# Final LayerNorm of an AdaLN layer: 1/std and bias by a power on GpSimd, gates two blocks behind, first and last block in halves

**Trace summary.** The page is one execution under the profiler, slowest core; times in us unless marked ns, Lnnn a source line. Parts: engine busy times, 40 slices in busy tenths (PEclk is TensorE's granted clock), DMA queues, the critical chain, the costliest instruction groups (busy, mean ns, idle before and its releaser), DMA issues.

```text
span 798.1 us, 18303 instructions
## 1 busy us (share of the span) xinstructions
PE 706.5 (89%) x6366; PEld 546.1 (68%) x6366; DVE 550.9 (69%) x1279; ACT 351.2 (44%) x694; POOL 417.5 (52%) x517
## 2 busy tenths in 40 slices
PE   4999999999998998869889999999999999999800
PEld 3466566665646564748768899988999898899700
DVE  6895687878786878877677555577655557655467
ACT  4444646454545453315444333345333335333245
POOL 1255247465564646575464565556555556555513
PEclk9999999999999999979999999999999999999955
DMA  8215072332322232538666333235332233332388
GB/s 293 79 54 164 1 228 78 123 115 85 105 87 74 89 100 88 193 94 285 188 190 188 53 53 51 49 51 144 53 53 47 47 51 41 55 53 47 86 256 178
DMA packets 72126, 85.13 MB, mean 107 GB/s; under 512 B 16248, under 2 KB 61576, under 8 KB 71952
## 3 DMA queue, kind: packets, MB, share of 16 engines
q1 hardware_dynamic: 45888, 44.12, 17.7%
q0 software_dynamic: 15600, 25.18, 16.7%
q10 hardware_dynamic: 10592, 15.25, 5.9%
HBM read 50.83 MB, written 33.69 MB: 106 GB/s over the span
## 4 chain that ended last, share of the span: by engine, by line
PE 50%; DVE 22%; issue 10%; ACT 8%; DMA 4%; POOL 3%; ACTq 1%; DVEq 1%; SPq 0%; POOLq 0%
PE bank L298 15%; PE bank L299 15%; PE bank L300 15%; DVE r_sb L1101 2%; DMA moe_sum<-y_w,idcur 2%; PE bank L1875 2%; DVE weight_pool L1300 2%; DMA xm<-expert_lists 1%; POOL x L552 1%; DVE newton L1044 1%; DVE fin_st L1520 1%; DVE front_pool L1300 1%; DVE rT L1106 1%; DVE sq L1411 1%; DVE newton L1042 1%
## 5 line engine op out<-in xcount | busy, mean ns | idle before, releaser
L923 ACT ACTIVATE r_sb<-bank,b1c 128x256 f32<-128x256 f32 x288 | 119.3, 473 | 226.6 <-PE bank L300 221.3
L662 POOL DMA_INDIRECT moe_sum<-y_w,idcur x72 | 118.9, 1651 | 159.8 <-DVE y_w L1421 132.3
L298 PE MATMUL bank<-xmT,weight_pool 128*128 128x256 f16 x400 | 110.1, 275 | 2.7 <-DVE xmT L1404 2.2
L298 PE MATMUL bank<-weight_pool,sq 128*128 128x256 f16 x400 | 109.8, 274 | 2.8 <-DVE sq L1413 2.7
L299 PE MATMUL bank<-xmT,weight_pool 128*128 128x256 f16 x400 | 110.1, 275 | 0.0
L300 PE MATMUL bank<-xmT,weight_pool 128*128 128x256 f16 x400 | 110.1, 275 | 0.0
L299 PE MATMUL bank<-weight_pool,sq 128*128 128x256 f16 x400 | 109.8, 274 | 0.0
L300 PE MATMUL bank<-weight_pool,sq 128*128 128x256 f16 x400 | 109.8, 274 | 0.0
L1413 DVE TENSOR_TENSOR sq<-r_sb,sq 128x512 f16<-128x512 f32 x144 | 103.0, 715 | 5.0
L1411 DVE CAST sq<-r_sb 128x512 f16<-128x512 f32 x144 | 66.1, 459 | 57.0 <-ACT r_sb L923 54.4
L1421 DVE SCALAR_TENSOR_TENSOR y_w<-bank,wcur,b2w 128x256 f32<-128x256 f32 x72 | 31.4, 477 | 83.7 <-PE bank L300 78.9
(11 more groups left out here) (269 smaller groups left out, 1803.1 us busy)
## 6 DMA issues: line engine op xcount, KB each, us to landing
xm<-expert_lists SPq DMA_DIRECT2D x37, 256.0 KB, 3.0
front_pool<-in_x SPq DMA_DIRECT2D x16, 512.0 KB, 3.7
mixer_w<-in_W1T ACTq DMA_DIRECT2D x4, 1024.0 KB, 4.9
mixer_w<-in_W2T ACTq DMA_DIRECT2D x4, 1024.0 KB, 8.1
out_x<-tmp POOLq DMA_DIRECT2D x7, 512.0 KB, 3.7
moe_sum<-h2x SPq DMA_DIRECT2D x7, 512.0 KB, 4.4
weight_pool<-in_W1T ACTq DMA_DIRECT2D x3, 1024.0 KB, 5.8
weight_pool<-in_W2T ACTq DMA_DIRECT2D x3, 1024.0 KB, 9.7
```

The costliest lines, as they stand in the source:

```text
L298: pe.matmul(ps, sh, mh, start=first, stop=False)
L662: pool.indirect_dma_start(out=moe_acc, out_offset=bass.IndirectOffsetOnAxis(ap=idcur[:, j:j + 1], axis=0), in_=y_w[:, j, :], in_offset=Non ...
L923: act.activation(hf[:, c, :], bank[c // 2][:, (c % 2) * T:(c % 2 + 1) * T], ACT.Relu, bias=b1c[:, e * KF + c:e * KF + c + 1], scale=1 / WS)\
```

**Old kernel.**

| what | value |
|---|---|
| median of 3 runs (lowest, highest) | 800.13 us (797.22, 801.23) |
| profiled execution, its span | 799.83 us, 798.1 us |
| last expert rows issued, first load issued | 758.12 us, 762.04 us |
| first statistics, end of the last VectorE work | 765.59 us, 794.45 us |
| gates of blocks 2, 3, 4 start at | 777.24, 780.23, 783.22 us |
| VectorE busy in the stretch 775 to 780 us | 4.97 of 5.00 us |
| DMA share and rate in 775 to 780 us | 1.02, 184 GB/s |
| last store's queue instruction ends | 794.87 us |

**Computes.**

```python
x = L0_attn_hidden_states                          # (8, 512, 256) f32
mod = (_silu(L0_c) @ L0_wmod).reshape(8, 6, 1, -1)
sa, ca, ga, sb, cb, gb = (mod[:, i] for i in range(6))
ga = (2 * (ga >= 0) - 1) * jnp.maximum(jnp.abs(ga), 0.25)
gb = (2 * (gb >= 0) - 1) * jnp.maximum(jnp.abs(gb), 0.25)
h = _layernorm(x) * (1 + ca) + sa
x = x + ga * _L0_attn_ref(h, ...)                  # gated convolution mixer
h = _layernorm(x) * (1 + cb) + sb
x = x + gb * _L0_ffn_ref(h, ...)

def _L0_ffn_ref(tgt, Wr, br, W1, b1, W2, b2, gamma, beta):
    logits = einsum("bsd,ed->bse", tgt, Wr) + br
    top_v, top_i = jax.lax.top_k(logits, 2)        # 2 of 8 experts
    ...
    tgt2 = ...                                     # weighted sum of the two experts
    return _layer_norm(tgt + tgt2, gamma, beta)
```

**Modification.** 1/std is no longer sqrt on ScalarE and reciprocal on VectorE. GpSimd adds eps, negates the mean, raises variance + eps to the power -0.5 and multiplies for the bias: four operations of 128x4 per block, issued ahead of the accumulating store of three blocks earlier. VectorE keeps statistics and gates, and a gate now comes two blocks after the statistics (LAG = 2) instead of one. Block 0 is loaded in two halves, and VectorE starts after the first. Block 7 is gated and added in halves, and its waits on ScalarE are per row group.

```diff
--- before.py
+++ after.py
@@ -232,6 +232,8 @@
         fin_g = hT_all[:, 0:2 * NB * D].bitcast(F32).rearrange("p (b d) -> p b d", b=NB)
         eps_col = sb("eps_col", [P, 1])
         fin_std = sb("fin_std", [P, NB, SUB])
+        fin_nmean = sb("fin_nmean", [P, NB, SUB])
+        fin_half = sb("fin_half", [P, SUB])
         fin_rstd = sb("fin_rstd", [P, NB, SUB])
         fin_nbias = sb("fin_nbias", [P, NB, SUB])
         fin_st = sb("fin_st", [P, NB, SUB, 6])
@@ -251,7 +253,7 @@
         payload scattered base_ready table_step tables_ready filled meta_step xm_loaded
         meta_loaded xmT_ps xmT_hi xmT_lo w_conv w_ready b2_loaded l1_ps hf_done hm_hi hm_lo y_ps
         meta_used wcur_done b2_scaled b2w_done yw_done acc_added rows_added wait_passed
-        x1b_done x6_loaded fin_x6 fin_x7 out_stored early_filled row0_step acc_filled fin_g_loaded fin_step fin_sqrt fin_recip fin_norm fin_ready fin_mul
+        x1b_done x6_loaded fin_x6 fin_x7 out_stored early_filled row0_step acc_filled fin_g_loaded fin_half_loaded fin_step fin_scale fin_norm fin_ready fin_mul
         out_added
         """.split()
         S = {n: sem(n) for n in names}
@@ -478,7 +480,11 @@
             wait_alone(sp, S["xm_loaded"], total * 16 + 16)
 
             sp.wait_ge(S["acc_added"], total * (16 * TS) + 16 * TS)
-            for b in range(NB):
+            half = slice(0, SUB // 2)
+            sp.dma_start(fin_v[0][:, half, :], fin_rows(moe_acc, 0)[:, half, :]).then_inc(S["fin_half_loaded"], 16)
+            half = slice(SUB // 2, SUB)
+            sp.dma_start(fin_v[0][:, half, :], fin_rows(moe_acc, 0)[:, half, :]).then_inc(FIN_LOADED[0], 16)
+            for b in range(1, NB):
                 sp.dma_start(fin_v[b], (rows_of if b == NB - 1 else fin_rows)(moe_acc, b)).then_inc(FIN_LOADED[b], 16)
             for h in range(2):
                 half = slice(h * (SUB // 2), (h + 1) * (SUB // 2))
@@ -711,9 +717,29 @@
 
                 pool.dma_start(fin_rows(out_rows, b), fin_v[b], accum_op=ALU.add).then_inc(S["out_added"], 16)
 
-            for b in range(NB - 2):
-                pool.wait_ge(S["fin_mul"], b + 1)
-                add_out(b)
+            pool.memset(fin_half[:, :], -0.5).then_inc(S["fin_scale"], 1)
+
+            def scale(b):
+                wait_alone(pool, S["fin_step"], (b + 1) * (2 * SUB))
+                pool.tensor_scalar(fin_std[:, b, :], fin_mv[:, b, :, 1], EPS, None, ALU.add)\
+                    .then_inc(S["fin_scale"], 1)
+                pool.tensor_scalar(fin_nmean[:, b, :], fin_mv[:, b, :, 0], -1.0, None, ALU.mult)\
+                    .then_inc(S["fin_scale"], 1)
+                pool.wait_ge(S["fin_scale"], 3 * b + 2)
+                pool.tensor_tensor(fin_rstd[:, b, :], fin_std[:, b, :], fin_half[:, :], ALU.pow)\
+                    .then_inc(S["fin_scale"], 1)
+                pool.wait_ge(S["fin_scale"], 3 * b + 3 + 1)
+                pool.tensor_tensor(fin_nbias[:, b, :], fin_nmean[:, b, :], fin_rstd[:, b, :], ALU.mult)\
+                    .then_inc(S["fin_ready"], 1)
+
+            GATE_LAG = 2
+            for b in range(NB):
+                scale(b)
+                if b >= GATE_LAG + 1:
+                    pool.wait_ge(S["fin_mul"], b - GATE_LAG)
+                    add_out(b - GATE_LAG - 1)
+            pool.wait_ge(S["fin_mul"], NB - 2)
+            add_out(NB - 3)
             pool.wait_ge(S["x6_loaded"], 16)
             wait_alone(pool, S["fin_mul"], NB - 1)
             for h in range(2):
@@ -973,16 +999,12 @@
             def norm(b):
                 act.wait_ge(S["fin_ready"], b + 1)
                 for j in range(SUB):
-                    a = act.activation(fin_v[b][:, j, :], fin_v[b][:, j, :], ACT.Identity,
-                                       bias=fin_nbias[:, b, j:j + 1], scale=fin_rstd[:, b, j:j + 1])
-                a.then_inc(S["fin_norm"], 1)
+                    act.activation(fin_v[b][:, j, :], fin_v[b][:, j, :], ACT.Identity,
+                                   bias=fin_nbias[:, b, j:j + 1], scale=fin_rstd[:, b, j:j + 1])\
+                        .then_inc(S["fin_norm"], 1)
 
             for b in range(NB):
-                act.wait_ge(S["fin_step"], (b + 1) * (2 * SUB))
-                act.activation(fin_std[:, b, :], fin_mv[:, b, :, 1], ACT.Sqrt, bias=eps_col[:, :]).then_inc(S["fin_sqrt"], 1)
-                if b >= 1:
-                    norm(b - 1)
-            norm(NB - 1)
+                norm(b)
             for h in range(2):
                 half = slice(h * (SUB // 2), (h + 1) * (SUB // 2))
                 act.wait_ge(S["fin_x7"], h + 1)
@@ -1515,43 +1537,43 @@
 
 
             def stats(b):
-                dve.wait_ge(FIN_LOADED[b], 16)
+                if b == 0:
+                    dve.wait_ge(S["fin_half_loaded"], 16)
+                else:
+                    dve.wait_ge(FIN_LOADED[b], 16)
                 for j in range(SUB):
+                    if b == 0 and j == SUB // 2:
+                        dve.wait_ge(FIN_LOADED[b], 16)
                     dve.bn_stats(fin_st[:, b, j, :], fin_v[b][:, j, :]).then_inc(S["fin_step"], 1)
                 for j in range(SUB):
                     dve.wait_ge(S["fin_step"], b * (2 * SUB) + j + 1)
                     dve.bn_aggr(fin_mv[:, b, j, :], fin_st[:, b, j, :]).then_inc(S["fin_step"], 1)
 
-            def scale(b):
-                dve.wait_ge(S["fin_sqrt"], b + 1)
-                dve.reciprocal(fin_rstd[:, b, :], fin_std[:, b, :]).then_inc(S["fin_recip"], 1)
-                dve.wait_ge(S["fin_recip"], b + 1)
-                dve.scalar_tensor_tensor(out=fin_nbias[:, b, :], in0=fin_mv[:, b, :, 0], scalar=-1.0,
-                                         in1=fin_rstd[:, b, :], op0=ALU.mult, op1=ALU.mult)\
-                    .then_inc(S["fin_ready"], 1)
-
             def gate_rows(b):
-                dve.wait_ge(S["fin_norm"], b + 1)
+                dve.wait_ge(S["fin_norm"], (b + 1) * SUB)
                 dve.wait_ge(S["fin_g_loaded"], 16)
                 dve.tensor_tensor(fin_v[b], fin_v[b], fin_g[:, b:b + 1, :].to_broadcast([P, SUB, D]), ALU.mult)\
                     .then_inc(S["fin_mul"], 1)
 
-            LAG = 1
-            stats(0)
-            for b in range(NB):
-                if b + 1 < NB:
-                    stats(b + 1)
-                scale(b)
-                if b >= LAG:
+            def gate_last(b):
+                dve.wait_ge(S["x1b_done"], SUB)
+                for h in range(2):
+                    half = slice(h * (SUB // 2), (h + 1) * (SUB // 2))
+                    dve.wait_ge(S["fin_norm"], b * SUB + (h + 1) * (SUB // 2))
+                    dve.tensor_tensor(fin_v[b][:, half, :], fin_v[b][:, half, :],
+                                      fin_g[:, b:b + 1, :].to_broadcast([P, SUB // 2, D]), ALU.mult)\
+                        .then_inc(S["fin_mul"], 1)
+                    dve.wait_ge(S["fin_mul"], b + h + 1)
+                    dve.tensor_tensor(fin_v[b][:, half, :], fin_v[b][:, half, :], x1[:, half, :], ALU.add)\
+                        .then_inc(S["fin_x7"], 1)
+
+            LAG = 2
+            for b in range(NB + LAG):
+                if b < NB:
+                    stats(b)
+                if LAG <= b < NB + LAG - 1:
                     gate_rows(b - LAG)
-            for b in range(NB - LAG, NB):
-                gate_rows(b)
-            dve.wait_ge(S["x1b_done"], SUB)
-            dve.wait_ge(S["fin_mul"], NB)
-            for h in range(2):
-                half = slice(h * (SUB // 2), (h + 1) * (SUB // 2))
-                dve.tensor_tensor(fin_v[NB - 1][:, half, :], fin_v[NB - 1][:, half, :], x1[:, half, :], ALU.add)\
-                    .then_inc(S["fin_x7"], 1)
+            gate_last(NB - 1)
 
 
         @block.tensor
```

**Estimate beforehand.** VectorE was taken to set the final stage's pace, 3.0 us per block; its path would end 3 to 4 us sooner, but GpSimd's scales and the stores' transfers take most back: 800.1 to 799 us, forecast 799.0, range 796.3 to 803.0.

**Outcome.** Change in run time: +1.1%.

The changed kernel took 808.15 us (median of six runs, 805.97 to 809.91), the kernel before 797.75 us in runs on the same chips (median of six, 797.22 to 801.23). The ratio is 1.0113, with a 95% interval of 1.009 to 1.0136. The prediction of 799.0 us (796.3 to 803.0) missed, and on the wrong side.

A forecast was written before the change was run, and what follows sets the result against it.

The forecast's parts named there:

- What VectorE is relieved of: Final stage, VectorE: reciprocal and bias go, 0.26 us per block, so eight blocks gain at most 2.1 us.
- GpSimd's cycle: Final stage, GpSimd per block: three operations of 0.24 us, a power estimated at 1 us; 2.7 us with its store.
- The late first store: First accumulating store on GpSimd: waits for the scale of block 3, at 775.4 us against 772.77 before.
- The transfers: Six accumulating stores from 775.4, 3.0 us per 512 KB, landing 5.2 us after issue: end at 795.6 us.
- Finishing block 7 in halves: Last block, adds behind their own gates: could take some 2 us off block 7's own chain.
- GpSimd's last add: End of the stage, after scale 7 and two stores: begins near 789.4 us against 789.85 before.
- Loading block 0 in halves: Start of the final stage: statistics may start 0.3 us earlier, by estimate.
- The way to the other side: A GpSimd power of some 3 us makes each block 5 us with its store, about 815 us; slower given 0.15.

**Why the prediction was wrong.**

The main cause of the 1.1% is that the scale of each block (four small GpSimd operations, one of them a power) was put in series with the accumulating stores that only GpSimd issues, on an engine that then had no idle time, and whose small operations wait for VectorE's gates. With the scale alone put back on ScalarE and VectorE, and everything else of the change kept, the kernel took 801.41 us, a ratio of 1.002 to the kernel before, instead of 1.0113. The cost has two parts, which the traces show from the first load issue of the stage: VectorE's end moves from 32.4 to 37.4 us, and the tail behind it from 3.65 to 6.9 us. Of the 5.0 us of VectorE, 1.0 lies ahead of its first gate (10.2 us after the first load issue instead of 9.2), 2.4 between the starts of the first and the last gate (21.6 us instead of 19.2) and 1.6 behind that (5.65 us instead of 4.04). The rows of the kernel before for this:

```profile
771.25 1.22 DVE L1536 TENSOR_TENSOR s_f<-s_f,hT 128x1024 f32<-128x1024 f32 x1 [0.29 <-ACT s_f L976]
...
790.41 1.78 DVE L1536 TENSOR_TENSOR out_w<-out_w,hT 128x1024 f32<-128x1024 f32 x1 [0.74 <-ACT out_w L976]
```

- **What VectorE is relieved of.** The prediction counted 0.26 us per block for the reciprocal and the bias, and took it that VectorE would go on setting the pace. The size was about right: where VectorE had no idle time, with a multiplication in place of the power, its block took 2.70 us instead of 3.0. The second half was the step that failed: VectorE's gate waits for ScalarE, which waits for GpSimd's bias. GpSimd's cycle of four operations and a store came out at 2.7 us in the prediction's own terms, below VectorE's, and measured 3.43 us. Four of the seven intervals between gates took 3.4 us, where five of seven took 3.0 before; instead of the 2.1 us to be gained, 2.4 were lost between the first gate and the last.
- **Which term of GpSimd's cycle was off.** Not the power: it was estimated at 1 us and took 1.04. The store took 0.94. What was missing is that a GpSimd operation waits while VectorE's two-input gate runs. The bias takes 0.20 us alone and 0.84 us when the gate is under way (787.85 to 788.69, the gate ends at 788.63), once even 1.28. The rows show how this makes a pace: the bias of the next block ends with a gate (788.69), ScalarE's 2.07 us and the next gate's 1.23 us follow one another, and the bias after that ends with that gate, 3.4 us later; without the wait GpSimd's cycle would be 2.8 us by these rows. With a multiplication in place of the power (which leaves out 1/std) the same wait moved to the first operation (0.97 us instead of 0.23), the pace became 2.70 us and the kernel took 804.36 us. The Trainium skill says the same of this pair of engines (page "SBUF — State Buffer", section "SBUF: two separate sides"): when a VectorE operation with two inputs in SBUF and a GpSimd operation that reads SBUF meet, the one that starts first has the pair of ports they share for its whole instruction, and the other blocks. The trace agrees for a gate that starts first, with 0.84 us against 0.20. It doesn't for the power: the gate that started at 787.41, during the power (786.74 to 787.78), took 1.22 us as before the change.
- **The late first store.** The prediction saw that a store now stands behind scales, and put the first at 775.4 us. It was issued at 777.77, where the kernel before had 772.77. The scale of block 3 began at 775.0 instead of 773.7, behind that of block 2, and took 2.75 us instead of 1.7, as one of its operations was held for 0.9 us by a gate. The forecast also let 2.1 us pass between the third statistics and the end of the first gate without giving the terms; that gate ended at 772.96, not 772.1.
- **The transfers.** The prediction took 3.0 us for each accumulating store of 512 KB and 5.2 us from issue to landing. The landing held while stores were 2.7 us or more apart (5.0 to 5.9 us in all kernels). It summed to an end of the six stores at 795.6 us. But the last scale holds back one store until the next is due too: they were issued at 792.06 and 792.70, and the last landed 9.1 us after its issue, at about 801.8. With each store put ahead of the scale, the same work took 803.59 us instead of 808.15, and the tail was 3.3 us; the first store left some 3 us sooner there as well, so that run doesn't say which of the two was worth more.
- **Finishing block 7 in halves.** It was to save some 2 us and saved nothing. GpSimd's last add was forecast to begin near 789.4 us and began at 793.27. In the changed kernel the first half gate ran beside that add and took 3.60 us, the second half alone 0.68 us. With the scale back on the old engines the halves still met that add, and VectorE ended 0.2 us later than before (32.6 against 32.4). Moving the add to VectorE cured the gate (0.68 us) and brought VectorE's end forward by 3.65 us, but the span ended only 0.9 us sooner from the first load issue, as stores were still under way: the last accumulating one landed 8.9 us after its issue, and block 7's plain ones 6.9.
- **Loading block 0 in halves.** The estimate was a start 0.3 us earlier. The start came 0.7 us earlier, but block 1 landed 6.1 us after issue instead of 4.4, and VectorE stood 2.0 us for it. With block 0 loaded whole VectorE's first gate started 9.3 us after the first load issue instead of 10.2, and VectorE ended 36.6 us after the first load issue instead of 37.4 (806.29 us in time, whose interval overlaps that of the changed kernel).
- **The way to the other side.** It was named as a power of 3 us, with 815 us. GpSimd's pace was the right danger, but an unpriced wait brought it, not the power, and the chance of 0.15 for it was too low: GpSimd's cycle was forecast 2.7 us beside a pace of 3.0, so 0.3 us of error per block was all the room.
- **What did not change.** The description of the change says that a gate now comes two blocks after the statistics instead of one. In fact VectorE's order is the same in both kernels: the statistics of block 2 are taken ahead of the gate of block 0 (769.03 and 771.25 us before, 770.20 and 771.77 after). The changed loop only writes it another way, so no part of the result is due to it.

What stays open: with the scale back, the two halves leave the kernel 0.2% slower (1.0005 to 1.0035) although the stage takes 36.1 us in both traces; that profiled execution, at 800.06 us, was 1.4 us faster than its median, and no run tells which of the halves does it, if either. That the ring of bias, normalization and gate sets the 3.4 us is read from the rows; no run changed ScalarE's part of it. The longer "two stores together" end (11.7 to 13.2 us) was only seen with the scale ahead of the store; the two weren't varied apart at the same pace.

**What to carry to other kernels.**

Before moving small work to an engine that "has room", lay its new cycle out in order, with everything else that only this engine issues, and with the waits that the other engine's two-input operations put on it. If that cycle comes within a few tenths of a microsecond of the present pace, it can become the pace, as it did here (2.7 us forecast beside a pace of 3.0). Where stores must leave from the same engine, put the ready store ahead of the next computation: here that alone brought the ratio to the kernel before from 1.0113 to 1.0043. And follow the last stores to their landing, as the end of the compute is not the end of the kernel: with block 6's add moved to VectorE its end came 3.65 us sooner and the end of the stage only 0.9; with the stores ahead of the scales as well, the same move brought VectorE's end 2.1 us forward and the end of the stage 0.6 us back.

**What the runs showed of the hardware.**

- A power of 128x4 on GpSimd took 1.04 us, a multiplication of the same tiles 0.20 us.
- A GpSimd operation of 0.20 to 0.23 us took 0.80 to 1.28 us when VectorE's gate with two inputs in SBUF was running, and ended within 0.1 us of the gate's end (0.34 to 0.46 us where it began in the gate's last 0.4 us). The other way round, a half gate of 0.68 us took 3.60 us when two GpSimd adds ran: it ended after both. The two don't always go so: in the kernel before a whole gate of 1.22 us took only 1.78 beside the same adds and ended at 792.19, ahead of their end at 793.31.
- The power itself kept its 1.04 us though the gate started during it, and that gate kept its 1.22 us.
- Splitting a 512 KB load into two of 256 KB brought the first half 0.7 us earlier while the load behind it landed 6.1 us after its issue instead of 4.4 (4.5 to 6.1 in the five other kernels with this split).
- An accumulating store of 512 KB landed 5.0 to 5.9 us after its issue when the store before it was 2.7 us or more away, and 8.8 to 9.1 us when issued 0.6 us behind another in three kernels (7.6 in a fourth).
